# A two-layer transformer kernel on eight cores: another middle chunk in the held slot, value biases carried to the output row, small work of the first stage spread

## The diff under test

- `HELD_CHUNK` goes from 1 to 2: the third middle chunk uses the held slot, and the second one uses the bank of the first and the fourth. `chunks_to_end` says which value product a chunk waits for before it starts.
- The value biases are not added to the values any more (`tokens_out` has no bias product). `bv0 @ Wout` goes into the row that was the first output bias, `(bv0 @ Wout) @ w_ctx` into the gate's bias, and `bv1 @ Wout` into the second layer's output row. The folds become four.
- First stage: the second part of the queries is copied by VectorE (ScalarE before), the third part of the keys is subtracted by VectorE (GpSimd before), and the placed queries of the first layer are copied by VectorE (ScalarE before). The row of ones is no longer set by GpSimd.
- The planner's durations and its constants in `BONUS` and for warming products are changed.

```diff
@@ -52,7 +52,7 @@
 RING = 3
-HELD, HELD_CHUNK = 2, 1
+HELD, HELD_CHUNK = 2, 2
 PRING = 5
...
@@ -218,6 +218,14 @@
+def chunks_to_end(b):
+    same = [c for c in range(b) if (c == HELD_CHUNK) == (b == HELD_CHUNK)] + ([b - 2] if b > 1 else [])
+    return max(same, default=-1) + 1
...
@@ -260,17 +268,17 @@
 BONUS = {
-    ("max", "pe"): 0.197, ("key", "pe"): 0.096, ("weigh", "pe"): -0.081, ("out", "pe"): 0.338,
-    ("turn", "pe"): 0.31, ("turn", "act"): 0.467, ("turn", "sp"): 2.242, ("weigh", "act"): 0.165,
-    ("out", "dve"): 0.398, "mid": (0.347, 0.196, 0.401, 0.47), "last": (0.024, 0.3, 0.607), "first": 1.182,
-    "set": -1.45, ("of", "max"): (0, 0, 0, 0, 0, -0.034, 0, 0, 0),
-    ("of", "key"): (0, 0.096, 0, 0.006, 0, 0, 0, 0, 0)}
+    ("max", "pe"): 0.147, ("key", "pe"): 0.148, ("weigh", "pe"): 0.024, ("out", "pe"): 0.305,
+    ("turn", "pe"): 0.32, ("turn", "act"): 0.438, ("turn", "sp"): 1.73, ("weigh", "act"): 0.047,
+    ("out", "dve"): 0.315, "mid": (0.348, 0.196, 0.401, 0.439), "last": (0.039, 0.371, 0.527),
+    "first": (1.143, 1.069, 0.843, 0.743), "place": (1.003, 0.448), "set": -2.14,
+    ("of", "max"): (0, 0, 0, 0, 0, 0, 0, 0, 0.025), ("of", "key"): (0, 0, 0, -0.158, 0, 0.175, 0, 0, 0)}
 AHEAD = 0.18
...
-WINDOW_US, WARM_LEVEL, WARM_LEAST, WARM_SPARE, WARM_MOST = 3.41, 4414, 1281, 0.194, 6
+WINDOW_US, WARM_LEVEL, WARM_LEAST, WARM_SPARE, WARM_MOST = 3.41, 5877, 2040, 0.235, 6
...
@@ -709,7 +719,9 @@
         if stream[0] == "first":
-            return BONUS["first"] - 0.1 * (stream[1] % 2) - 0.3 * (stream[1] // 2)
+            return BONUS["first"][stream[1]]
+        if stream[0] == "place":
+            return BONUS["place"][stream[1]]
         return 1.0
...
@@ -1046,8 +1050,6 @@
                            ACT.Identity, bias=row_ones).then_inc(keys_set[layer], 1)
-            if layer == 0:
-                place_queries(lambda to, of: act.activation(to, of, ACT.Copy), entry)
...
@@ -1098,8 +1100,12 @@
         elif entry[0] == "place":
-            dve.wait_ge(picked[entry[1]], place_no[entry] + 1)
-            place_queries(dve.tensor_copy, entry)
+            _, layer, c, g = entry
+            _, (q0, q1) = chunk_columns(layer, c)
+            dve.wait_ge(picked[layer], place_no[entry] + 1)
+            dve.tensor_copy(Qs[layer][:, g * PAIRS:(g + 1) * PAIRS, q0:q1],
+                            slot(entry)[:, 1, 0:PAIRS * (q1 - q0)].rearrange("p (h t) -> p h t", h=PAIRS))\
+                .then_inc(queries_set[layer], 1)
...
@@ -1170,20 +1176,31 @@
             to = slot(entry)[:, 0, :]
+            o_turned, bv0_turned, bv1_turned = (fold.turned[:, n * P:(n + 1) * P] for n in range(3))
             if entry[1] == 0:
...
                 pe.wait_ge(handed.w_in[0], W_SEMS[0])
-                last = pe.transpose(to[:, 0:P], W("o0"), ident)
+                pe.wait_ge(rows_in, 32)
+                pe.transpose(to[:, 0:P], W("o0"), ident)
+                pe.transpose(to[:, P:2 * P], R("bv0"), ident)
+                last = pe.transpose(to[:, 2 * P:3 * P], R("bv1"), ident)
             elif entry[1] == 1:
-                pe.wait_ge(fold.folded, FOLDED[0])
+                pe.wait_ge(fold.folded, 1)
                 pe.wait_ge(fold.centering_made, 4)
-                pe.matmul(to[:, 0:P], fold.o_turned, W("ctx"), start=True, stop=True)
-                pe.matmul(to[:, P:2 * P], fold.all_ones, fold.bias_diagonal, start=True, stop=True)
-                last = pe.matmul(to[:, 2 * P:2 * P + 1], W("ctx"), C("bo0"), start=True, stop=True)
+                pe.matmul(to[:, 0:P], o_turned, W("ctx"), start=True, stop=True)
+                pe.matmul(to[:, P:2 * P], fold.all_ones, fold.bias_diagonal, start=True, stop=False)
+                last = pe.matmul(to[:, P:2 * P], bv0_turned, W("o0"), start=False, stop=True)
+            elif entry[1] == 2:
+                pe.wait_ge(fold.folded, 2)
+                pe.matmul(to[:, 0:1], W("ctx"), C("bo0"), start=True, stop=False)
+                last = pe.matmul(to[:, 0:1], fold.gate_and_row[:, 0:P], bv0_turned[:, 0:1], start=False, stop=True)
             else:
...
                 pe.wait_ge(handed.lin_ready, 2)
-                last = pe.matmul(to[:, 0:P], fold.centering, fold.w_lin, start=True, stop=True)
+                pe.matmul(to[:, 0:P], fold.centering, fold.w_lin, start=True, stop=True)
+                pe.matmul(to[:, P:2 * P], ident, R("bo1"), start=True, stop=False)
+                last = pe.matmul(to[:, P:2 * P], bv1_turned, W("o1"), start=False, stop=True)
             last.then_inc(fold.folds_mm, 1)
...
@@ -1363,12 +1380,10 @@
-def tokens_out(pe, to, src, weight, ones_row=None, bias=None):
+def tokens_out(pe, to, src, weight):
     for t in range(to.shape[-1] // P):
-        if bias is not None:
-            pe.matmul(to[:, t * P:(t + 1) * P], ones_row, bias, start=True, stop=False)
-        last = pe.matmul(to[:, t * P:(t + 1) * P], src[:, t * P:(t + 1) * P], weight, start=bias is None, stop=True)
+        last = pe.matmul(to[:, t * P:(t + 1) * P], src[:, t * P:(t + 1) * P], weight, start=True, stop=True)
     return last
...
@@ -1429,8 +1443,7 @@
         else:
-            s = "qk".index(name[0])
-            split_third(pool, parts(s, b)[:, 2, :], rest[s][b], parts(s, b)[:, 1, :], s_parted[s], (s_second[s], b + 1))
+            split_third(pool, parts(0, b)[:, 2, :], rest[0][b], parts(0, b)[:, 1, :], s_parted[0], (s_second[0], b + 1))
...
@@ -1444,10 +1457,9 @@
             split_first(act, parts(s, b)[:, 0, :], area(b, name), C(f"b{name}0")).then_inc(s_first[s], 1)
-        elif name in ("q2", "k2"):
-            s = "qk".index(name[0])
-            act.wait_ge(s_rest[s], b + 1)
-            act.activation(parts(s, b)[:, 1, :], rest[s][b], ACT.Copy).then_inc(s_second[s], 1)
+        elif name == "k2":
+            act.wait_ge(s_rest[1], b + 1)
+            act.activation(parts(1, b)[:, 1, :], rest[1][b], ACT.Copy).then_inc(s_second[1], 1)
         elif name == "v":
...
@@ -1465,6 +1477,11 @@
             split_left(dve, rest[s][b], area(b, name), C(f"b{name}0"), parts(s, b)[:, 0, :]).then_inc(s_rest[s], 1)
+        elif name == "q2":
+            dve.wait_ge(s_rest[0], b + 1)
+            dve.tensor_copy(parts(0, b)[:, 1, :], rest[0][b]).then_inc(s_second[0], 1)
+        elif name == "k2":
+            split_third(dve, parts(1, b)[:, 2, :], rest[1][b], parts(1, b)[:, 1, :], s_parted[1], (s_second[1], b + 1))
...
@@ -1477,16 +1494,13 @@
         elif name == "v":
-            if b == 0:
-                pe.wait_ge(rows_in, 32)
-                pe.wait_ge(ones_set, 1)
             pe.wait_ge(x_ready, b + 1)
-            tokens_out(pe, area(b, "v"), xT[b], W("v0"), ones_row, R("bv0")).then_inc(v_mm, 1)
+            tokens_out(pe, area(b, "v"), xT[b], W("v0")).then_inc(v_mm, 1)
...
-def middle_stage(nc, ctx, u, W, C, R, S, scr, ps, handed, x_tm, attn_tm, own_tm, vs, ident, ones_row, norms,
+def middle_stage(nc, ctx, u, W, C, R, S, scr, ps, handed, x_tm, attn_tm, own_tm, vs, ident, norms,
                  rows_in, wx_of, fold):
...
@@ -1573,11 +1587,11 @@
             if b == 0:
-                pool.wait_ge(fold.folded, FOLDED[1])
+                pool.wait_ge(fold.folded, 2)
                 pool.wait_ge(handed.v_made[0], len(FIRST_CHUNKS))
...
                     pool.wait_ge(handed.s_parted[0][side], len(FIRST_CHUNKS))
-            pool.tensor_tensor(tiles_of(xo[b]), tiles_of(xs_tm[b]), row_over(fold.o_ctx_and_bias_row[:, P:], chunks[b][1]),
+            pool.tensor_tensor(tiles_of(xo[b]), tiles_of(xs_tm[b]), row_over(fold.gate_and_row[:, P:], chunks[b][1]),
                                ALU.add).then_inc(xo_ready, 1)
...
@@ -1605,13 +1619,15 @@
             ln4.wait_scaled(pool, b)
+            if b == 0:
+                pool.wait_ge(fold.folded, 4)
             mine, other = by_share(xs_tm[b])
...
             pool.wait_ge(own_scaled, 3 * (b + 1))
-            pool.tensor_tensor(own[b], own[b], row_over(R("bo1"), chunks[b][1] // SHARE), ALU.add)\
+            pool.tensor_tensor(own[b], own[b], row_over(fold.lin_and_row[:, P:], chunks[b][1] // SHARE), ALU.add)\
                 .then_inc(handed.last_made[0], 1)
...
@@ -1731,15 +1749,15 @@
                     pe.wait_ge(handed.s_parted[0][side], len(FIRST_CHUNKS))
-            elif b != HELD_CHUNK:
-                pe.wait_ge(v_made, b if b == HELD_CHUNK + 2 else b - 1)
+            elif chunks_to_end(b):
+                pe.wait_ge(v_made, chunks_to_end(b))
             turn(pe, bank[b], attn[b], ident).then_inc(at_turned, 1)
...
             if b == 0:
-                pe.wait_ge(fold.folded, FOLDED[1])
+                pe.wait_ge(fold.folded, 2)
             pe.wait_ge(aT_ready, b + 1)
             tokens_out(pe, bank[b], aT[b], W("o0"))
-            pe.matmul(other_half[b], fold.o_ctx_and_bias_row[:, 0:P], aT[b], start=True, stop=True).then_inc(c_mm, 1)
+            pe.matmul(other_half[b], fold.gate_and_row[:, 0:P], aT[b], start=True, stop=True).then_inc(c_mm, 1)
```

(72 more changed lines are left out.)

8 lines of the change are left out of this document (2 added, 6 removed).

## What the kernel has to compute

```python
# first layer; 16 heads of 8, causal
qkv = layer_norm(x) @ qkv_w + qkv_b
attn = softmax(mask(q @ k.T / sqrt(8))) @ v
attn = attn @ out_w + out_b
x1 = x + attn
xs, vs = layer_norm(x1), 0
for _ in range(8):
    u = tanh(attn @ w_ctx + xs @ w_x + b_inl)
    vs = vs + 0.1 * (u - xs - vs)
    xs = xs + 0.1 * vs
x2 = x1 + xs
x = layer_norm(x + x2 + gelu(layer_norm(x2) @ ff_w1 + ff_b1) @ ff_w2 + ff_b2)
x = layer_norm(x + x @ weight.T + pooled(x) @ disha)
# second layer; 16 heads of 8, no mask
q, k, v = split(x @ Wqkv + bqkv)
x = layer_norm(x + softmax(q @ k.T / sqrt(8)) @ v @ Wout + bout)
out = layer_norm(x + relu(x @ W1 + b1) @ W2 + b2)
```

## Where the time went without the edit

| | before |
|---|---|
| time, median of 3 runs | 330.62 us (329.64 to 330.77) |
| time of the profiled execution | 329.27 us |
| span of its slowest core | 327.5 us |
| spans of the other cores | 324.1 to 326.0 us |
| granted TensorE clock, eight cores | 0.991 to 0.998 of full speed |
| VectorE busy (DVE) | 257.8 us, 79% of the span |
| ScalarE busy (ACT) | 236.5 us, 72% |
| GpSimd busy (POOL) | 126.4 us, 39% |

### One profiled run, no edit

One profiled execution on the slowest core, in us unless ns is written; L12 is line 12 of the kernel. 1 busy time (PEld: TensorE's weight loads), 2 busy tenths in 40 slices (PEclk: granted clock), 3 DMA queues, 4 the chain that ended last, 5 costly groups with the idle time before them and its releaser, 6 DMA issues.

```text
span 327.5 us, 9136 instructions; the slowest of 8 cores (324.1 to 327.5 us)
## 1 busy us (share of the span) xinstructions
PE 294.1 (90%) x3444; PEld 151.6 (46%) x3444; DVE 257.8 (79%) x514; ACT 236.5 (72%) x411; POOL 126.4 (39%) x337
## 2 busy tenths in 40 slices
PE   6998888889889998999999998899999888989983
PEld 2783443434434454455445433333545443355753
DVE  7519998589799788789997999979746888996343
ACT  3782765457889787799879771898887888888731
POOL 4674443565476145523532713113162250012122
PEclk9999999799999999999999999999999999999998
DMA  5053629011002000000460230000000000000000
GB/s 129 0 194 82 203 69 195 5 32 51 3 0 69 2 1 2 3 1 2 147 145 5 68 78 2 1 5 0 3 2 2 6 4 4 3 2 2 3 18 16
DMA packets 16050, 12.77 MB, mean 39 GB/s; under 512 B 3304, under 2 KB 15368, under 8 KB 16008
## 3 DMA queue, kind: packets, MB, share of 16 engines
q1 hardware_dynamic: 15720, 11.99, 13.5%
q10 hardware_dynamic: 288, 0.21, 0.4%
HBM read 6.83 MB, written 5.18 MB: 37 GB/s over the span
## 4 chain that ended last, share of the span: by engine, by line
PE 50%; DVE 22%; ACT 9%; issue 8%; SPq 6%; POOL 3%; DMA 2%; POOLq 0%; ACTq 0%; DVEq 0%
DVE l_negp L1061 12%; PE ps L1244 10%; PE ps L1202 6%; PE ps L1225 5%; PE ps L1754 4%; ACT l_pT L1010 4%; SPq L957 3%; PE ps L1280 3%; PE ps L1775 2%; PE ps L1361 2%; PE ps L1770 2%; PE ps L1371 2%; DVE l_negm L1061 2%; DMA w_sb<-in_w_pack 2%; PE ps L1264 2%
## 5 line engine op out<-in xcount | busy, mean ns | idle before, releaser
L1010 ACT ACTIVATE l_pT<-ps 128x1024 f32<-128x1024 f32 (+1 forms) x144 | 138.5, 975 | 27.8 <-PE ps L1225 21.1
L1061 DVE TENSOR_REDUCE l_negp<-ps 128x2 f32<-128x1024 f32 (+3 forms) x120 | 139.9, 1182 | 16.7 <-PE ps L1202 13.6
L1244 PE MATMUL ps<-l_pT,vs 128*9 128x256 f32 (+1 forms) x1408 | 83.7, 334 | 1.4 <-ACT l_pT L1010 0.6
L1202 PE MATMUL ps<-Ks,Qs 48*128 48x512 bf16 (+3 forms) x368 | 56.2, 328 | 7.0 <-DVE l_negp L1061 1.8
L1225 PE MATMUL ps<-Qs,Ks 51*128 51x256 bf16 (+1 forms) x704 | 53.3, 247 | 2.6 <-DVE l_negp L1061 1.0
L1244 PEld LDWEIGHTS ps<-l_pT,vs 128*9 128x9 f32 x1408 | 26.2, 89 | 27.2 <-issue 19.3
L1225 PEld LDWEIGHTS ps<-Qs,Ks 51*128 51x128 bf16 x704 | 23.3, 94 | 28.8 <-issue 11.8
L1202 PEld LDWEIGHTS ps<-Ks,Qs 48*128 48x128 bf16 x368 | 17.2, 93 | 41.0 <-issue 30.1
L978 POOL CAST l_mparts<-l_negm 128x8 bf16<-128x8 f32 (+1 forms) x36 | 7.0, 195 | 69.3 <-DVE l_negm L1071 60.7
L990 POOL TENSOR_SCALAR_AFFINE_SELECT l_pT<-l_pT 128x512 f32<-128x512 f32 x32 | 20.3, 637 | 28.1 <-ACT l_pT L1010 28.0
L1061 DVE TENSOR_REDUCE l_negm<-ps 128x2 f32<-128x768 f32 (+3 forms) x24 | 23.6, 1040 | 0.4 <-PE ps L1209 0.2
(11 more groups left out here) (180 smaller groups left out, 437.3 us busy)
## 6 DMA issues: line engine op xcount, KB each, us to landing
Ks<-scr_k SPq DMA_DIRECT2D x4, 288.0 KB, 5.6
scr_q<-Ks SPq DMA_DIRECT2D x2, 384.0 KB, 3.2
scr_k<-Ks SPq DMA_DIRECT2D x2, 384.0 KB, 4.1
Ks<-scr_k SPq DMA_DIRECT2D x8, 96.0 KB, 2.3
Qs<-l_mrows SPq DMA_DIRECT2D x48, 3.0 KB
Qs<-scr_q SPq DMA_DIRECT2D x6, 96.0 KB, 2.3
Qs<-scr_q SPq DMA_DIRECT2D x2, 288.0 KB, 4.6
x_tm<-in_x SPq DMA_DIRECT2D x4, 128.0 KB, 4.4
```

The source lines that it names most:

```text
L1010: act.activation(dst, src, ACT.Exp, scale=SCALE).then_inc(exped, 1)
L1061: dve.tensor_reduce(dst, src, AX_X, ALU.max, negate=True).then_inc(reduced, 1)
L1202: last = pe.matmul(outs[par], Qs[s.layer][r:r + PRODUCT_ROWS, s.g * PAIRS + h2, qs:qs + P], Ks[s.layer][r:r + PRODUCT_ROWS, s.g * PAIRS + ...
L1244: last = pe.matmul(pv_ps[VCOLS * h:VCOLS * h + HD + 1, x.lo:s.nq], vs[s.layer][:, x.kt + i, s.g * GH + h, :], pT[m % PRING][:, h, i * s.nq ...
```

## Forecast, written ahead of the run

TensorE was taken to set the pace. From 330.6 us, 2.9 us came off for its removed work, with first-stage moves and chunk order each counted as zero, giving 327.7 us, between 323.5 and 332.5 us.

## Timing with the edit

Run time went up by 3.6%.

| | before | after |
|---|---|---|
| time | 330.62 us, median of 5 | 342.6 us, median of 5 |
| ratio after to before | | 1.0358 (95% interval 1.0331 to 1.0384) |
| time of the profiled execution | 329.27 us | 341.32 us |
| span of its slowest core | 327.5 us | 339.6 us |
| spans of the other cores | 324.1 to 326.0 us | 334.8 to 336.4 us |

The change made the kernel slower by 12.0 us by these medians, 3.6% by the ratio. One of the five executions after, in which the four cores of one die had a granted clock of 0.86 to 0.94, took 359.99 us; the ratio leaves it out, and by the ratio the loss is 11.8 us. The slowest core of the trace after had a lower granted clock (0.83 between 60 and 80 us, 0.985 in the mean); the other seven, at 0.997 to 1.000, took 334.8 to 336.4 us, 10 to 11 us more than the seven of before (324.1 to 326.0 us), so the clock is not the matter.

What follows compares the result with a forecast made beforehand.

Steps and rivals of the forecast that it cites:

- TensorE loses 4.8 us, of which 60%, 2.9 us, come off: TensorE, whole kernel: bias products out, fewer small records added, 4.8 us less work; 60% counted as time saved, 2.9 us.
- their forecast 6.2 us: TensorE: value bias products removed, 3.1 us in the first stage and another 3.1 us in the middle stage.
- the new folds' 1.3 us: TensorE: added transposes and products for output rows and gate, about seven small records at 0.19 us, 1.3 us.
- The first stage gains 0.7 us and VectorE's added work, four to five us, gives it back: First stage: copies and key differences moved to VectorE save 0.7 us, cancelled by VectorE's four to five added microseconds.
- The order of the chunks: zero for both together: Middle chunks: attention gets ahead with three slots, second layer's first load comes about 12 us later; together zero.
- The other side: late load, VectorE and ScalarE idle around 160 to 170 us, 332.7 us: Strongest counter-case: late second-layer load idles VectorE and ScalarE, 5 us lost against 2.9 gained; slower had chance 0.21.
- TensorE's busy share of 90%: Whole span: TensorE busy 90% and half the chain of waits, so taken to set the pace; VectorE next at 22%.

## Looking back

### Why the prediction was wrong

The forecast was 327.7 us, between 323.5 and 332.5 us; the kernel took 342.6 us, 12.0 us more than before and not 2.9 less.

**The main cause.** The order of work that the planner lays down for all engines is what costs. With the held slot, the work and the warming levels of the change kept, and only the planner's table of priorities replaced by one searched for them, the kernel took 332.1 us, 1.0056 times the kernel before (1.0036 to 1.0077); the change as it stands is at 1.0358. So some 10 of the 12 us are the order, and the rest of the change taken together costs 0.6% in this better one. This does not say that the new constants are worse than the old: slot and work with the old ones were not run. The parts do not add: the moved work alone (old slot, old constants) took 339.7 us, the slot alone 368.2 us, the constants alone (priorities and warming levels) 353.9 us, against 330. Each of these edits makes the planner lay the lists of all engines anew, and constants that suit one version can be poor for another.

**Where the time went.** In the changed kernel the second middle chunk ends at 178 us and not at 156, beside the third. The first transfer of the second layer's keys starts at 188.7 us and not at 165.9, and between 160 and 200 us VectorE is busy for 25.4 us where it was 36.3: 10.8 us missing, about what the kernel lost. Three kernels with the third chunk in the held slot, and the kernel before, stand in one row here, by start of that transfer, VectorE's busy time in the window and time: before 165.9, 36.3 and 330.6 us; slot and work with other priorities 175.5, 32.6 and 332.1; the change 188.7, 25.4 and 342.6; the slot alone 196.9, 14.3 and 368.2. The row does not go on where the second chunk is in the held slot: the constants alone had 149.2 and 34.8 and took 353.9 us, the moved work alone had VectorE busy for 35.2 us and took 339.7 us, and with priorities searched for it the same work had 156.7 and 36.9 and took 334.1 us. So lateness shows where the changed kernel idles; it is not shown to be all of the loss, as the load was not delayed by itself in an unchanged order, and an early load alone saves nothing.

Point by point:

- *TensorE loses 4.8 us, of which 60%, 2.9 us, come off.* The work went as forecast: without warming products TensorE is busy for 284.2 us before and 280.1 us after, 4.1 us less. The share that comes off was put too high. With the 32 bias products left out and every engine's order kept, the time fell by 2.6 us (ratio 0.9919, 0.9886 to 0.9952), where 60% of their forecast 6.2 us would have been 3.7 us. By their row they are busy for 6.6 us, so some 40% of it came off. That 2.6 lies so near the forecast 2.9 is in part luck, as the forecast had the new folds' 1.3 us taken off and this run has no new folds. The folds' price was not measured alone. Two small slips in the sum: the diff adds six products and not about seven, and 6.2 less 1.3 is 4.9.
- *The first stage gains 0.7 us and VectorE's added work, four to five us, gives it back.* By its rows the added work is 6.0 us (2.8 us of placed copies, 1.7 us of key differences, 1.5 us of copies of the queries' second part); VectorE's whole busy time rose by 3.3 us, and with the work alone by 5.7 us. Neither side of this was priced in time. With priorities searched for it, the work in the old slot still took 334.1 us, 3.4 us over the kernel before. A part of that is the granted clock: its two cores at 0.994 took 326.6 us, against 324.1 to 326.0 us before at 0.992 to 0.998, and the one at 0.974 took 332.6 us. How the rest divides between VectorE's added work and a plan still not good enough stays open.
- *The order of the chunks: zero for both together.* This is the step that failed, and in it the time that the second chunk takes. It was put to run from 127 to 168 us, 41 us long, though in the kernel before it took 69 us (87 to 156). It ran from 121 to 178 us, 57 us, and ended in step with the third chunk. So the load came 23 us later and not 12. The direction of each half was seen: attention got ahead (the third range of the first layer ended at 127.0 us, before at 137.2), and the load came later. But the lead was lost again: the first layer's last range, left alone with two chunks beside it and with two slots from 128 to 179 us, stretched from 62 to 82 us. The forecast zero took a good plan for granted. With the other table of priorities the second chunk did end at 169.0 us, the load came 10 us later than before, and the kernel was within 0.6% of the one before.
- *The other side: late load, VectorE and ScalarE idle around 160 to 170 us, 332.7 us.* The wait is the one that the trace shows, but 5 us were put on it where the kernel lost 12 us, and 15 us against the forecast. VectorE and ScalarE lacked work up to 200 us and not only for 10 us. Its 332.7 us also lay just outside the stated range.
- *The constants* got no term at all, though they were in the diff. Another table is worth 10 us on the changed kernel, and the new constants cost 24 us on the kernel before, so no sum that leaves the plan out could be sure of 2.9 us.

One more sign was misread. TensorE's busy share of 90% was taken as the pace. After, it is 91%, with 14 us more busy, in a kernel 12 us slower: warming products, products of an identity that do no work of the kernel, fill the gaps (products of that identity are 6.46 us of TensorE's 37.3 between 160 and 200 us, before 0.94 of 38.3). With only the warming levels put back TensorE was busy for 6.1 us less and the time was 344.8 us, no better. The Trainium skill's page "Perfetto Trace Analysis", section "Identifying the Most-Contended Engine", says that a share of busy matmul time is a poor measure of how near that engine is to its limit. This case's trace agrees with the conclusion, for a reason of its own: filler counts as busy. VectorE's gaps told of the loss, TensorE's did not.

### What to carry to other kernels

Where an order is laid down ahead of time by a planner with fitted constants, an edit of work or buffers is a new plan, and the local sum of the edit (2.6 us here) is small beside what the plan can move (10 to 38 us here). Ask which chunk feeds the next phase's first transfer, and what else the engines can do until it lands; take the durations of chunks for this from the trace. That finds the stretch where work can run out, but it is not the whole price: the kernel with the earliest load here took 353.9 us. Compare two such kernels only with the constants fitted to each, and read idle time on an engine that gets no filler work.

### What the runs showed of the hardware

The same f32 subtraction to bf16, 128x256, took 669 ns on GpSimd and 430 ns on VectorE; the placed copy of 128x512 from PSUM took 598 ns on ScalarE and 688 ns on VectorE. The 32 bias products are 6.6 us busy by their own row, yet with them out TensorE's busy time fell only from 294.1 to 292.1 us and its weight loads' from 151.6 to 148.0 us, while the time fell by 2.6 us. Each record is 287 ns long, so 32 of them are 9.2 us and the 6.6 us show that they lie over each other; the busy time of their row is not what they cost. Six of eight cores with the moved work alone had a granted clock of 0.72 to 0.83 between 200 and 220 us and took 334.8 to 338.3 us; the two at 1.00 there took 332.7 and 333.0 us.
